# Two grouped attentions: the projections of the next half group stand between the steps of the running one

## The edit

A group's work is cut into two halves of four batches. The projection chunks of half n+1 are put, one or two at a time, between the steps of half n, by a table of slots: one chunk after the value product, a second one behind the output product. Layer 3 with 6 chunks per half has one or two per step in turn, layer 1 with 8 has two in each step. The values' transposes of the next half go into the last step of a half. Scores, softmax, its transposes and the head outputs have one buffer each instead of two, and the output product of a batch follows its value product at once, with one chunk between them. PSUM banks 6 and 7 alternate between chunks and value transposes.

The weights of a group come in six pieces (four query heads, keys, values), each loaded and split again as soon as its last chunk is done, and the output weights have two buffers. At the start of a layer only four batches are normalised and transposed before the first chunk; the other four are mixed with the chunks. The output bias of layer 3 is added to the residual in the second group, one batch per step, instead of ahead of all projections. All loops over groups are unrolled.

```diff
+            HALF = B // 2
+            U = 2 * KVH
+            NU = G + 2 * nsrc
...
+            at_E, at_ET = take(G * nk), take(G * nk)
+            Eb, ET = view(at_E, G * nk), view(at_ET, G * nk)
...
+            oT = [part(take(G * P), 1, G * P)[:, 0, :] for _ in range(2)]
...
+            def ahead(g, b):
+                n, i = 2 * g + b // HALF, b % HALF
+                unit, slot = (n + 2, 0) if i == HALF - 1 else (n + 1, i + 1)
+                chunks = [(unit, c) for c in SLOTS[slot]] if unit < U else []
+                turns = [(n + 1, NU + s) for s in range(nsrc)] if i == HALF - 1 and n + 1 < U else []
+                return chunks, turns
...
+            pbank = lambda u: 6 + place[u] % 2
...
+            T = bank[:, 2:2 + nsrc, :]
+            O_, Y_ = bank[:, 4, :], bank[:, 5, :]
+            S = bank[:, 0:nsrc, :]
...
+                def reload(g, p):
+                    sp.wait_ge(*s_pj(pj_no[(2 * g - 1, LAST[p])]))
+                    load(g, p)
...
+                def chunk(u):
+                    n, c = u
+                    g, half, p = n // 2, n % 2, piece_of(c)
+                    bank_free(u)
+                    if half == 0:
+                        pe.wait_ge(*s_ws(g * NP + p + 1))
+                    w = (w_hi[p], w_lo[p])
+                    x = source_of(c)
+                    for k in range(KC):
+                        mm = product3(pe, bank[0:HD, pbank(u), :], [w_[:, k, :] for w_ in w],
+                                      [x_[:, k, half * 512:(half + 1) * 512] for x_ in x], k == 0, k == KC - 1)
+                    mm.then_inc(s_pj.sem, 1)
...
+                for b in range(HALF):
+                    turn(b)
+                pe.wait_ge(*s_xl(HALF))
+                for c in range(NU):
+                    if c == G:
+                        pe.wait_ge(*s_cs(1))
+                    chunk((0, c))
+                    if c < HALF:
+                        turn(HALF + c)
...
+                for g in range(KVH):
                     for b in range(B):
+                        chunks, turns = ahead(g, b)
+                        turn_E(g, b)
                         if b + 1 < B:
+                            scores(g, b + 1)
+                        elif g + 1 < KVH:
+                            scores(g + 1, 0)
+                        values(g, b)
+                        if turns:
+                            turn_v(turns[0])
+                        if chunks:
+                            chunk(chunks[0])
+                        if turns[1:]:
+                            turn_v(turns[1])
+                        out_product(g, b)
+                        if chunks[1:]:
+                            chunk(chunks[1])
+                        if prep and b in (1, 3, 5):
+                            turn_w(g, b // 2)
...
# VectorE, one step
+                        et(g, b)
                         if b:
+                            add_out(g, b - 1)
+                        if nxt[0] < KVH:
+                            mx(*nxt)
+                        if turns:
+                            v_out(turns[0])
+                        o_low(g, b)
+                        if chunks and not of_act(chunks[0]):
+                            proj_out(chunks[0])
+                        if nxt[0] < KVH:
+                            en(*nxt)
+                        if turns[1:]:
+                            v_out(turns[1])
+                        if bias and g == 1:
+                            far = (b + HALF) % B * D
+                            dve.tensor_tensor(X[:, far:far + D], X[:, far:far + D], tb, ALU.add)
+                        if chunks[1:] and not of_act(chunks[1]):
+                            proj_out(chunks[1])
                         if prep and b in (1, 3, 5):
                             j = b // 2
                             dve.wait_ge(sp_T, g * 3 + (j + 1))
                             round4(dve, bank[0:w_h[j], 3, :], w_W[j][0:w_h[j], :], w_h[j], D // BLK).then_inc(sp_rs, 1)
...
+        sp_x1, pe_x1, act_x1, pool_x1, dve_x1, x1_projected, x1_counts = gqa(1, 96, 4, 2, False, {},
+                                                                             [[0, 1], [2, 3], [4, 5], [6, 7]])
+        sp_x3, pe_x3, act_x3, pool_x3, dve_x3, _, _ = gqa(3, 128, 8, 1, True, x1_counts, [[0, 1], [2], [3, 4], [5]])
```

More of the change, by code:

```diff
@@ L696, in rescale4, with gqa @@
             return e.tensor_tensor(blocks(w), blocks(v), each(pw_s[0:p, 0:n], p, n), ALU.mult)
[L698 to L705, removed]
+        GQA = ("wq0_loaded", "wq1_loaded", "wq2_loaded", "wq3_loaded", "wk_loaded", "wv_loaded", "wo_loaded", "xn", "xT", "xT_out", "xT_low", "context_split", "high_parts", "wqkv_split",
+               "wo_split", "proj", "proj_out", "vT_out", "vT_turned", "S", "max", "E", "E_normed", "T", "ET", "O", "oT",
+               "oT_low", "Y", "X")
+        gqa_sems = {n: sem("gqa_" + n) for n in GQA}
+        def gqa(L, HD, KVH, nsrc, bias, before, SLOTS):
             nonlocal o
@@ L722, in gqa @@
             src = [cp, xp] if nsrc == 2 else [cp]
[L723 to L728, removed]
+            at_w, at_o = take(NP * KC * HD), take(G * D)
+            w_raw = [view(at_w + p * KC * HD, KC * HD).rearrange("p (k n) -> p k n", k=KC) for p in range(NP)]
+            w_lo = [part(at_w + p * KC * HD, KC, HD) for p in range(NP)]
+            kv_hi = W0F + 8192
+            if L == 3:
+                o = SCR
+            w_hi = [part(take(KC * HD), KC, HD) for p in range(G)] + [part(kv_hi + p * KC * HD, KC, HD) for p in range(2)]
+            at_wo = [at_o, take(G * D)]
+            wo_raw = [view(at, G * D).rearrange("p (a n) -> p a n", a=G) for at in at_wo]
+            wo_lo = [part(at, G, D) for at in at_wo]
+            wo_hi = [part(take(G * D), G, D) for _ in range(2)]
             qT = view(take(G * TOK), G * TOK).rearrange("p (h n) -> p h n", h=G)
@@ L740, in gqa @@
[L740 to L758, removed]
@@ new lines, in gqa @@
+            n_ = f"x{L}_"
+            if prep:
+                tb = view(take(D), D)
+                w_G = view(take(KC * SHARE), KC * SHARE).rearrange("p (k n) -> p k n", k=KC)
+                w_W = [rows[:, 16 + i * D:16 + (i + 1) * D] for i in range(3)]
+                w_h = [P, P, SHARE - 2 * P]
+            nm, sm, rc = small[:, 100:100 + G], small[:, 108:108 + G], small[:, 116:116 + G]
+            sig = lambda n: Signal(gqa_sems[n], before.get(n, 0))
+            s_wl, s_wo, s_xn, s_xT, s_xTo = [sig(n) for n in GQA[0:NP]], sig("wo_loaded"), sig("xn"), sig("xT"), sig("xT_out")
@@ new lines, in braid @@
+            def braid(chunks, turns):
+                out = []
+                for i in range(max(len(chunks), len(turns))):
+                    out += turns[i:i + 1] + chunks[i:i + 1]
+                return out
+            first_turns = [(0, NU + s) for s in range(nsrc)]
+            users = [(0, c) for c in range(NU)] + [(1, SLOTS[0][0])] + braid([(1, c) for c in SLOTS[0][1:]], first_turns)
+            for g_ in range(KVH):
+                for b_ in range(B):
+                    users += braid(*ahead(g_, b_))
@@ new lines, in gqa @@
+            place = {u: i for i, u in enumerate(users)}
+            of_act = lambda u: V0 <= u[1] < NU
+            dve_no, act_no, pj_no = {}, {}, {}
+            for u in users:
+                if of_act(u):
+                    act_no[u] = len(act_no) + 1
+                else:
+                    dve_no[u] = len(dve_no) + 1
+                if u[1] < NU:
+                    pj_no[u] = len(pj_no) + 1
+            assert len(users) == U * (NU + nsrc)
+            pbank = lambda u: 6 + place[u] % 2
@@ L769, in load_o @@
                 def load_o(g):
[L770 to L777, removed]
@@ L779, in sp_f @@
+                for p in range(NP):
+                    load(0, p)
                 load_o(0)
@@ L794, in pe_f, with turn @@
             def pe_f(pe):
[L795 to L798, removed]
+                def turn(b):
+                    pe.wait_ge(*s_xn(b + 1))
+                    if b >= 2:
+                        pe.wait_ge(*s_xl(b - 1))
                     for k in range(KC):
-                        mm = pe.transpose(bank[:, u, k * P:(k + 1) * P], xn[u][:, k * P:(k + 1) * P], eye[:, :])
-                    mm.then_inc(s_xT, 1)
@@ new lines, in turn, with bank_free @@
+                        mm = pe.transpose(bank[:, b % 2, k * P:(k + 1) * P], xn[b % 2][:, k * P:(k + 1) * P], eye[:, :])
+                    mm.then_inc(s_xT.sem, 1)
+                def bank_free(u):
+                    m = place[u]
+                    if m >= 2:
+                        last = users[m - 2]
+                        if of_act(last):
+                            pe.wait_ge(*s_vo(act_no[last]))
+                        else:
+                            pe.wait_ge(*s_pjo(dve_no[last]))
@@ new lines, in turn_v, with scores @@
+                def turn_v(u):
+                    n, s = u[0], u[1] - NU
```

(247 more changed lines are left out.)

357 lines of the change are left out of this document (86 added, 271 removed).

## The program it belongs to

```python
def _L1_xattn_ref(latents, context, Wq, Wk, Wv, Wo):   # 16 heads of 96, 4 key/value groups
    hidden = jnp.concatenate([context, latents], axis=1)          # 256 keys
    q = (latents @ Wq.T).reshape(b, q_len, H, HD)
    k = (hidden @ Wk.T).reshape(b, s_len, KV, HD)
    v = (hidden @ Wv.T).reshape(b, s_len, KV, HD)
...
    scores = jnp.einsum('bkgqd,bksd->bkgqs', q, k) * scale
    attn = jax.nn.softmax(scores.astype(jnp.float32), axis=-1).astype(q.dtype)
    out = jnp.einsum('bkgqs,bksd->bkgqd', attn, v)
...
    return out @ Wo.T
# layer 3: 32 heads of 128, 8 key/value groups, 128 keys of the context alone, biases on q, k, v and the output
x = x + jnp.tanh(g_xattn[1]) * _L1_xattn_ref(_layernorm(x, axis=-1), ctx_4096, ...)
x = x + jnp.tanh(g_xattn[3]) * _L3_xattn_ref(_layernorm(x, axis=-1), ctx_4096, ...)
```

## Where the time went without the edit

| | before |
|---|---|
| time, median of 3 runs (lowest, highest) | 2219.59 us (2215.6, 2221.97) |
| span of the profiled execution | 2220.1 us |
| PE busy | 1858.9 us (84%), 7976 matmuls |
| VectorE (DVE) busy | 1300.2 us (59%) |
| ScalarE (ACT) busy | 574.2 us (26%) |
| GpSimd (POOL) busy | 379.0 us (17%) |
| DMA | 73.06 MB, 33 GB/s over the span |

### Profiler output for the unedited kernel

The page is one execution under the profiler, slowest core; times in us unless marked ns, Lnnn a source line. Parts: engine busy times, 40 slices in busy tenths (PEclk is TensorE's granted clock), DMA queues, the critical chain, the costliest instruction groups (busy, mean ns, idle before and its releaser), DMA issues.

```text
span 2220.1 us, 24643 instructions
## 1 busy us (share of the span) xinstructions
PE 1858.9 (84%) x7976; PEld 1253.7 (56%) x7976; DVE 1300.2 (59%) x2186; ACT 574.2 (26%) x1774; POOL 379.0 (17%) x300
## 2 busy tenths in 40 slices
PE   5999676999999988788599899898998956899587
PEld 2555353676667664344377677676776745455233
DVE  5899764363636363773744635636546475564686
ACT  1455363131313121221221312313213113111000
POOL 1444232210101000000413213122132123000000
PEclk9899786999999998899699999999999987999779
DMA  4000200001000100120011111111111023000000
GB/s 182 0 0 0 73 1 0 22 3 34 9 27 14 57 23 15 38 90 0 3 44 40 47 58 40 41 55 49 38 35 51 27 59 102 0 0 0 5 14 19
DMA packets 26112, 73.06 MB, mean 33 GB/s; under 512 B 3400, under 2 KB 8840, under 8 KB 22872
## 3 DMA queue, kind: packets, MB, share of 16 engines
q1 hardware_dynamic: 21432, 58.49, 7.6%
q0 software_dynamic: 4640, 14.09, 2.3%
HBM read 64.84 MB, written 7.73 MB: 33 GB/s over the span
## 4 chain that ended last, share of the span: by engine, by line
PE 55%; DVE 19%; issue 11%; DVEq 5%; ACTq 3%; ACT 2%; DMA 2%; POOL 2%; SPq 0%; POOLq 0%
PE bank L71 28%; PE bank L1814 7%; PE bank L893 4%; PE bank L836 4%; DVE slab L1084 2%; PE bank L871 2%; DVE small L424 2%; PE bank L1394 2%; ACTq L956 2%; DVE small L1076 1%; PE bank L1385 1%; DVEq L431 1%; DVE slab L1107 1%; DMA slab<-in_ctxT 1%; PE bank L1845 1%
## 5 line engine op out<-in xcount | busy, mean ns | idle before, releaser
L71 PE MATMUL bank<-x_part,x_part 128*128 128x512 f32 (+2 forms) x2176 | 619.3, 405 | 10.2 <-DVE X L1125 10.1
L71 PEld LDWEIGHTS bank<-x_part,x_part 128*128 128x128 f32 (+2 forms) x2176 | 401.4, 188 | 121.8 <-DVE X L1125 22.9
L986 POOL TENSOR_TENSOR x_part<-slab,x_part 128x2048 fp32r<-128x2048 f32 (+5 forms) x50 | 158.1, 3182 | 406.8 <-ACTq L923 406.0
L953 ACT ACTIVATE slab<-bank,small 128x128 f32<-128x128 f32 (+1 forms) x384 | 149.3, 401 | 187.7 <-DVE small L1076 186.5
L71 PE MATMUL bank<-x_part_-4096_65,x_part 128*128 128x512 f32 x512 | 165.6, 402 | 8.4 <-DVE slab L1055 6.7
L893 PE MATMUL bank<-slab 128*96 128x512 f32 (+1 forms) x256 | 129.6, 608 | 47.8 <-DVE slab L1107 47.8
L1814 PE MATMUL bank<-slab 128*128 128x512 f32 (+1 forms) x384 | 150.1, 548 | 0.7 <-ACT slab L1753 0.7
L836 PEld LDWEIGHTS bank<-slab 96*128 96x128 f32 (+1 forms) x1024 | 127.8, 193 | 25.3 <-issue 24.1
L1076 DVE TENSOR_REDUCE small<-bank 128x4 f32<-128x512 f32 (+1 forms) x96 | 83.1, 866 | 96.5 <-PE bank L836 96.5
L836 PE MATMUL bank<-slab 96*128 96x128 f32 (+1 forms) x1024 | 131.1, 277 | 0.0
L71 PE MATMUL bank<-x_part_-4096_49,x_part 128*96 128x512 f32 x384 | 124.8, 400 | 1.7 <-DVE x_part L1031 1.7
(11 more groups left out here) (241 smaller groups left out, 2831.0 us busy)
## 6 DMA issues: line engine op xcount, KB each, us to landing
slab<-in_wq SPq DMA_DIRECT2D x8, 1024.0 KB, 4.8
slab<-in_wo SPq DMA_DIRECT2D x8, 1024.0 KB, 4.8
slab<-in_ctx SPq DMA_DIRECT2D x16, 256.0 KB, 2.7
slab<-in_ctxT SPq DMA_DIRECT2D x2, 2048.0 KB, 7.7
quantised_gate_up<-slab SPq DMA_DIRECT2D x16, 256.0 KB
slab<-in_wq SPq DMA_DIRECT2D x4, 768.0 KB, 4.3
slab<-in_wo SPq DMA_DIRECT2D x4, 768.0 KB, 5.4
X<-in_x SPq DMA_DIRECT2D x2, 1024.0 KB, 6.8
```

What stands on the lines that cost most here:

```text
L71: mm = pe.matmul(to, l, r, start=first and i == 0, stop=last and i == 2)
L953: act.activation(Eb[b % 2][:, at:at + nk], bank[:, 2 * (b % 2) + at // 512, at % 512:at % 512 + nk], ACT.Exp, bias=nm[b % 2][:, h:h + 1], ...
L986: pool.tensor_tensor(low_[0:n], w[0:n], high[0:n].bitcast(F32), ALU.subtract)
```

## Expected

TensorE was taken as the engine the others wait for, so only its idle time could go. Layer 3's groups 22, layer 1's 10 and the openings 26 sum to 58 us saved: 2162 us, between 2120 and 2205.

## Measured

The kernel now needs 1.5% less time.

The changed kernel takes 2184.51 us (median of 4 runs, 2181.36 to 2187.16) against 2217.6 us before (4 runs beside it): a ratio of 0.9851, 95% interval 0.9832 to 0.987. It is 33 us faster, where 58 us were forecast; the time lies in the range, and the change is clear of the noise.

The account below looks back on a forecast made before the run.

Parts of the forecast that it names:

- Layer 1: Layer 1's attention: about 4.5 us gained per group, 18 us, less 8 at its end, plus an estimated 6 in its opening.
- Layer 3: Layer 3's attention: about 3.4 us gained per group, 27 in all, less 5 at its end, plus about 20 in its opening.
- The rounding's stall: Layer 3's groups: softmax copy queues behind VectorE's weight rounding, an estimated 2.4 us lost three times, 7 us a group.
- The rest of a group: Layer 3's groups: TensorE's 9.0 us idle time and up to 1.6 us of clock come back, before the rounding's loss.
- The tail: End of layer 3, where no chunks are left to fill TensorE's gaps: 5 us lost.
- Layer 3's opening: Start of layer 3: its 33 us hold 17.44 us of TensorE and 12.34 us of bias additions; about 20 us go.
- The other side: Single buffers close each step's loop across three engines: 1.5 us more in 96 steps, 144 us, near 2305 us; slower 0.09.

## Afterwards

### Why the time fell, and by less than forecast

The main cause of the 33 us: chunks of the next half group stand between the steps of the running one, and TensorE runs them while VectorE and ScalarE hand over. The periods, from a group's first head output to that of the next group, became 33.6 us shorter in all: 21.7 us in layer 1's three and 11.9 us in layer 3's seven. The openings, from a layer's variances to its first head output, gave 25.9 us more (chunks that only moved from there to the layer's end are not counted). The ends, from the last group's first head output on, took back 26.5 us: their last steps have no chunks to fill them, and in layer 3 the rounding stalls them too.

Two experiments bear on the cause. With all chunks in one block per half, and single buffers, half groups, weight pieces and unrolling kept, the kernel took 2417.44 us, 233 us more than the changed one. With nothing but the loops of the kernel before unrolled it took 2220.09 us, a ratio of 1.0011 (0.9998 to 1.0023). The openings' share is read from the trace: no run put the shorter normalisation or the moved bias additions back alone. It hangs on the place of the chunks too, for in the kernel with the block the openings, counted alike, gave only 10.7 us. No run kept two buffers beside the chunks, so the price of single buffers by themselves is not known.

**Layer 1 (forecast 16 us, measured 21.6).** TensorE's idle 5.6 us per group were to go but for about one, 4.5 us a group. The mean period fell by 7.2 us, from 110.2 to 103.0, and in one such group TensorE is busy in all 103.00 us. That mechanism was right. The sum came near because its misses partly cancel: the three periods gave 21.7 us where 13.5 were forecast, the opening 9.4 instead of 6 (its first chunk starts 10.2 us behind the variances, not 19.4), and the last group took back 9.5 in place of 3.5 (a tail of 8 less 4.5).

**Layer 3 (forecast 42 us, measured 11.5).** This is where the forecast was too high: by 15 us at the tail, 12 us in the seven periods and 3.5 us in the opening.

- *The rounding's stall* was sized well. VectorE runs in order, and the rounding of quantised weights (2.7 us) stands ahead of the copy of the transposed softmax that the value product waits for. TensorE waited 2.2 to 2.6 us three times a group, 2.4 were forecast. With the rounding put behind the copy, one step later, the mean period fell from 86.9 to 79.3 us, so the stall costs 7.6 us a group (7 forecast): in one group compared, 5.9 us of waits went, and TensorE's busy time fell by 1.2 us, at a granted clock of 1.00 instead of 0.98. In all it costs 59.6 us: the kernel took 2124.89 us. This cost is larger than the whole measured gain. It cancels most of what the chunks give to layer 3, where the period went from 88.6 to 86.9 us only.
- *The rest of a group* was to come out without loss: 9.0 us of idle time and 1.6 us of clock returned, less the stall, 3.4 us gained a group. The period fell by 1.7 us. Even with the rounding out of the way, 79.3 us remain, not the 77.8 that this sum takes for TensorE's work (88.4 less 9.0 and 1.6): a window of one such group still shows 1.7 us of waits, and the second group, which took over the bias additions, lasts 81.4 us where the others last 78.9 to 79.3.
- *The tail* was the term that was most mis-sized. It was put at 5 us of loss for the steps that have no chunks left. From the first head output of the last group to the end of the layer the loss is 17.0 us, with the moved chunks taken out, against 1.6 in the forecast (5 less one group's gain of 3.4): 15 of the 30 us that are missing. In the kernel before, the head outputs of the last group follow each other by 4.6 to 6.7 us; in the changed kernel the last ones do so by 8.6 to 10.3 us. TensorE's waits in the changed kernel's last 55 us of layer 3, and the granted clock (third from the right) in the last 45:

```profile
PE bank L71 <- DVE x_part L1164: 8.4, 5, 1.8
PE bank L915 <- DVE slab L1158: 5.0, 3, 2.2
```
```profile
1733.00:1778.00 45.00, 29.07 (x116) 21.04 (x116) 24.45 (x51) 9.03 (x37) 2.12 (x2) 0.89 0.03 10
```

The first row is the output product that waits 1.7 us per step for the low part of the head outputs, the second the value product that waits for the copy. The forecast left out that the rounding stalls the tail as well, and the clock: 0.89 is a mix of the two levels. With the rounding a step later the last group ran 9.5 us shorter (66.7 instead of 76.2 us), so the rounding is the larger part of this loss. The same views of that kernel, its last 57 and 45 us of layer 3 (L906 is the transposes of the softmax):

```profile
PE bank L71 <- DVE x_part L1164: 8.4, 5, 1.8
PE bank L906 <- DVE slab L1154: 2.6, 3, 1.1
PE bank L915 <- DVE slab L1158: 0.8, 1, 0.8
```
```profile
1672.00:1717.00 45.00, 30.75 (x147) 21.66 (x145) 30.94 (x58) 10.05 (x38) 3.19 (x3) 1.00 0.05 16
```

The lower clock went with the rounding's stall. The 7.5 us of loss that remain stand beside waits at the full clock, 8.4 us of them for the low part.

**Layer 3's opening (forecast 20 us, measured 16.5).** The first chunk starts 11.5 us behind the variances instead of 19.9, since four batches and not eight are normalised before it, and the wait of 6.74 us behind the bias additions, which stood after the second chunk, is gone: together 15.1 of the 16.5 us. That the normalisations of the second half are held up by GpSimd was tried as the reason for the missing 3.5 us: with GpSimd's operation cut into eight, the opening ended 1.7 us sooner and the time stayed, 2186.26 us.

**The other side** that the forecast named was single buffers that cost 1.5 us in each of 96 steps and end near 2305 us. The kernel with the chunks in one block shows waits of that kind: 13.0 us for the low parts in 8 steps of layer 3, and 2417.44 us, longer than that forecast, as other waits and a granted clock of 0.91 came with them. Where chunks stand between the steps these waits are covered; VectorE's own order brought one back, and the steps without chunks at a layer's end have them still.

### What to carry to other kernels

Work put between the steps of a pipeline can stand in for double buffers, as it did in layer 1's groups, as long as every step has some; count what the steps without it cost, the last ones above all. When buffers go from two to one, look through the order of each in-order engine for side work that stands just ahead of the copy that the busiest engine now waits for: moving such work by half a step was worth more here (59.6 us) than the whole change (33 us). Judge the two ends of a stage apart from its periods.

### What the runs showed of the hardware

A VectorE operation from SBUF to SBUF stood still beside a GpSimd operation until that one had ended. In layer 3's opening of the changed kernel, VectorE's and GpSimd's rows:

```profile
1067.57 5.85 DVE L204 TENSOR_SCALAR slab<-X,mv,rstd 128x512 f32<-128x512 f32 x1
...
1074.60 0.53 DVE L204 TENSOR_SCALAR slab<-X,mv,rstd 128x512 f32<-128x512 f32 x1
```
```profile
1064.13 9.00 POOL L1054 TENSOR_TENSOR x_part<-slab,x_part 128x4096 fp32r<-128x4096 f32 x1 [4.26 <-ACT x_part L980]
```

The same normalisation takes 0.53 us alone and 5.85 us here, and it ends at 1073.42, just behind GpSimd's 1073.13. With GpSimd's 9.0 us cut into eight, 10.4 us in all, the longest beside them was 1.44 us. The Trainium skill's page "SBUF — State Buffer", section "Who interferes with whom", says that VectorE in one of its two-port modes, which an operation of this kind can enter under conditions, contends with GpSimd for a shared port pair, that whoever issues first holds it for the whole instruction, and that the other one is blocked. Both traces agree with the blocking; in which mode the operation ran they do not show.

The bias additions that the change moved into layer 3's second group met the same. One took 5.10 us where most take 0.68, beside a GpSimd operation of 4.69 us, and the value product behind it and the rounding waited 3.23 us, not about 2.2:

```profile
1236.55 5.10 DVE L1217 TENSOR_TENSOR X<-X,slab 128x512 f32<-128x512 f32 x1
```
```profile
1236.40 4.69 POOL L1054 TENSOR_TENSOR x_part<-slab,x_part 128x2048 fp32r<-128x2048 f32 x1 [7.89 <-ACT x_part L980]
```
```profile
1245.49 2.08 PE L915 MATMUL bank<-slab 128*128 128x512 f32 x2 [3.23 <-DVE slab L1158]
```

A stall of 2.46 us in a busy stretch was followed by the lower clock. Two windows of the changed kernel behind the value product that waited so long and starts at 1397.94, and one behind a value product that waited 2.23 us and starts at 1462.02, the granted clock third from the right:

```profile
1399.00:1402.70 3.70, 3.70 (x11) 2.88 (x10) 0.80 (x2) 2.71 (x10) 0.74 (x1) 0.54 0.19 71
1402.70:1406.20 3.50, 3.50 (x18) 2.82 (x18) 1.53 (x3) 0.00 (x0) 0.55 (x1) 1.00 0.00 0
1462.60:1466.00 3.40, 3.40 (x16) 2.59 (x15) 1.97 (x5) 2.13 (x10) 0.00 (x0) 1.00 0.21 77
```

Behind the first stall the clock is 0.54 for 3.7 us, mostly the level of 1.2 GHz, then 1.00, which is 2.4 GHz. Behind the stall of 2.23 us it is 1.00, so not every such stall costs more than itself. That there are these two levels is what the Trainium skill's page "TensorE: Matmul & The Clock Gate", Part 1, says; the granted clock of 0.50 in the first 11.5 us of layer 3's opening and the 1.00 of a full group of layer 1 agree.

With the group loops unrolled and nothing else changed, the two instruction queues moved 1.10 MB instead of 0.47, and the time did not move (a ratio of 1.0011, 0.9998 to 1.0023).
